# Attention in an audio tower: contexts and scores summed by accumulating transposes

## What was changed

For heads 1 to 3, 98 columns of score products at a time become the stationary operand of an accumulating transpose, so the sum over 16 comes out transposed; ScalarE copies it to SBUF, and two transposes bring it back. All four heads' context products are laid out with one row of 896 columns for each of 14 keys, and accumulating transposes add the keys and give the transposed contexts at once. Weights are divided by their sum before the product. The product of head 1 is split 10 and 4 keys, those of heads 2 and 3 in halves, and VectorE takes half of head 2. The projection has groups of 3, 2 and 2 tiles. The products' buffer moves into memory that the convolution's weights use later, so the copies into those come after the scores.

```diff
-            scores(1)
+            score_columns(1, (0, DH), True)
             values(1)
-            scores(3)
-            contexts(0)
-            contexts(3)
+            scores_back(1)
+            score_columns(2, (0, DH), True)
+            scores_back(2)
+            score_columns(3, QK_HALVES[0], False)
+            contexts((0,), (0, T), False)
+            score_columns(3, QK_HALVES[1], True)
+            residual_and_bias(0)
+            scores_back(3)
+            residual_and_bias(1)
+            for part in range(2):
+                contexts((1, 2), PV_PARTS[1][part], part == 1)
+            contexts((3, 4), PV_PARTS[2][0], False)
+            attention_out(0)
+            contexts((5, 6), PV_PARTS[3][0], False)
+            contexts((3, 4), PV_PARTS[2][1], True)
+            contexts((5, 6), PV_PARTS[3][1], True)
+            residual_and_bias(2)
+            for k in (1, 2):
+                attention_out(k)
...
+            def score_columns(hd, part, last):
+                lo, hi = part
+                for e in range(lo, hi):
+                    for k in range(2):
+                        a = e * SS + k * SH
+                        ins = mm(ps[ST_BANK[hd]][0:SH, k * P:(k + 1) * P], prod[:, QK_SLOT[hd], a:a + SH], ident_s[:],
+                                 start=(e == 0 and k == 0), stop=(e == DH - 1 and k == 1), is_transpose=True)
...
+            def contexts(tiles, part, last):
+                lo, hi = part
+                for i in tiles:
+                    for s in range(lo, hi):
+                        ins = mm(context_columns(i), pv[:, s, i * P:(i + 1) * P], ident_s[:],
+                                 start=(s == 0 and i in (0, 3, 5)), stop=(s == T - 1 and i in (2, 4, 6)), is_transpose=True)
...
 ScalarE
-            for k, m in enumerate((0, 3)):
-                A(wu_h[:, m], raw02[:, k], ACT.Copy).then_inc(S("wu_h_done"), 1)
+            score_rows(1)
             exps(1)
             values(1)
+            score_rows(2)
             exps(2)
+            score_rows(3)
+            A(wu_h[:, 0], raw02[:, 0], ACT.Copy).then_inc(S("wu_h_done"), 1)
             exps(3)
+            A(wu_h[:, 3], raw02[:, 1], ACT.Copy).then_inc(S("wu_h_done"), 1)
...
-            context_rows(0)
+            for k in range(len(LN_GROUPS)):
+                context_rows(k)
             A(wu_h[:, 1], wu12[:, 0], ACT.Copy).then_inc(S("wu_h_done"), 1)
-            context_rows(1)
...
 VectorE
+            normalise_weights(0)
-            for hd in (2, 3):
-                product_qk(V, hd).then_inc(S(f"prod{hd}"), 1)
+            product_qk(V, 2).then_inc(S("prod2"), 1)
             softmax_in(1)
-            denominator(0)
-            score_inner(2)
+            product_qk(V, 3, *QK_HALVES[0]).then_inc(S("prod3"), 1)
+            normalise_weights(1)
             softmax_in(2)
-            denominator(1)
+            product_qk(V, 3, *QK_HALVES[1]).then_inc(S("prod3"), 1)
+            normalise_weights(2)
+            product_pv(V, 2, 0)
             softmax_in(3)
-            denominator(2)
-            product_pv(V, 3).then_inc(S("pv3"), 1)
-            denominator(3)
-            sum_inner(1)
-            for hd in (0, 1):
-                context(hd)
-            sum_inner(2)
-            for hd in (2, 3):
-                context(hd)
+            normalise_weights(3)
+            for part in range(2):
+                product_pv(V, 3, part)
```

More of the change, by code:

```diff
@@ L43 @@
 POOL_QK = (1,)
[L44 to L49, removed]
+E_OUTER = (1, 2, 3)
+QK_SLOT = (0, 1, 2, 0)
+QK_HALVES = ((0, DH // 2), (DH // 2, DH))
+SH = SS // 2
+ST_BANK = {1: 5, 2: 3, 3: 5}
+S_BANK = (4, 6, 0, 4)
+E_BANK = {3: 7}
+PV_PARTS = (((0, T),), ((0, 10), (10, T)), ((0, T // 2), (T // 2, T)), ((0, T // 2), (T // 2, T)))
 ROW_LO = 32
@@ L54 @@
 TILES = [range(0, 4), range(4, NT)]
-O_TILES = [range(0, 3), range(3, NT)]
 LN_GROUPS = [range(0, 3), range(3, 5), range(5, NT)]
+C_BANKS = (6, 2, 3)
+O_BANKS = (0, 1, 2)
 H2_BANKS = (5, 4, 7)
@@ L83 @@
 FILL = (11, 7, 1, 4)
-IDLE_BANK, EPS_BANK, EPS_COL = 0, 6, 256
+IDLE_BANK, EPS_BANK, EPS_COL = 0, 6, 400
 HW = N // 2
@@ L144, in build @@
         wrc1_l = sb("wrc1_l", [P, KRC, D], F32R)
+        front = ExitStack()
+        sb("raw02_room", [P, 2 * 3 * DHID], F32, front)
+        prod = sb("prod", [P, 3, DH * SS], F32, front)
+        front.close()
         raw = sb("raw", [P, KSH * DHID])
@@ L198, in build @@
         qt = sb("qt", [P, HR, RW], F32, att)
-        prod = sb("prod", [P, HR, DH * SS], F32, att)
-        pv = prod
+        pv = sb("pv", [P, T, HR * RW], F32, att)
         es = sb("es", [P, HR, SS], F32, att)
@@ L204, in build @@
         sden = sb("sden", [P, HR, T], F32, att)
-        ctx_s = sb("ctx_s", [P, N], F32, att)
+        sT = sb("sT", [SH, 2, 2 * P], F32, att)
         att.close()
@@ L282, in build @@
         h_t, x1_t, x3_t, on_t, h2_t, z_t, zt_t = (tile_list(t) for t in (h, x1, x3, on, h2, z, zt))
-        o_ps = bank_tiles((0, 1), O_TILES)
+        o_ps = bank_tiles(O_BANKS, LN_GROUPS)
         h2_ps = bank_tiles(H2_BANKS, LN_GROUPS)
@@ L323, in qkv, with context_columns, product_qk @@
             return ps[bank][:, a:a + RW].rearrange("p (s e) -> p s e", e=DH)
-        def head(ap, h):
-            return ap[:, h * RW:(h + 1) * RW].rearrange("p (s e) -> p s e", e=DH)
         def score(h):
             return ps[S_BANK[h]][:, 0:SS]
-        def context_sum(h):
-            return ps[O_BANK[h]][:, 0:RW]
+        def context_columns(i):
+            k = [k for k, tiles in enumerate(LN_GROUPS) if i in tiles][0]
+            col = (i - LN_GROUPS[k][0]) * P
+            return ps[C_BANKS[k]][:, col:col + P]
         def weight(h):
             return (ps[E_BANK[h]][:, 0:SS] if h in E_BANK else es[:, h, :]).rearrange("p (r s) -> p r s", s=T)
-        def product_qk(engine, h):
+        def product_qk(engine, h, lo=0, hi=DH):
             q_ap = qt[:, h, :].rearrange("p (r e) -> p r e", e=DH) if h in POOL_QK else qkv(0, h)
             if h in E_OUTER:
-                k_ap = kt[:, h, :].rearrange("p (e o s) -> p e o s", o=1, s=T).broadcast_to([P, DH, T, T])
-                q_ap = q_ap.rearrange("p r (e o) -> p e r o", o=1).broadcast_to([P, DH, T, T])
-                o_ap = prod[:, h, :].rearrange("p (e r s) -> p e r s", r=T, s=T)
+                k_ap = kt[:, h, :].rearrange("p (e o s) -> p e o s", o=1, s=T)[:, lo:hi].broadcast_to([P, hi - lo, T, T])
+                q_ap = q_ap.rearrange("p r (e o) -> p e r o", o=1)[:, lo:hi].broadcast_to([P, hi - lo, T, T])
+                o_ap = prod[:, QK_SLOT[h], :].rearrange("p (e r s) -> p e r s", r=T, s=T)[:, lo:hi]
             else:
@@ L350, in product_qk, with product_pv @@
                 q_ap = q_ap.rearrange("p r (o e) -> p r o e", o=1).broadcast_to([P, T, T, DH])
-                o_ap = prod[:, h, :].rearrange("p (r s e) -> p r s e", s=T, e=DH)
+                o_ap = prod[:, QK_SLOT[h], :].rearrange("p (r s e) -> p r s e", s=T, e=DH)
             return engine.tensor_tensor(o_ap, q_ap, k_ap, ALU.mult)
[L354 to L364, removed]
+        def product_pv(engine, h, part):
+            lo, hi = PV_PARTS[h][part]
+            e_ap = weight(h).rearrange("p r (s o) -> p s r o", o=1)[:, lo:hi].broadcast_to([P, hi - lo, T, DH])
+            v_ap = vt[:, h, :].rearrange("p (s o e) -> p s o e", o=1, e=DH)[:, lo:hi].broadcast_to([P, hi - lo, T, DH])
+            o_ap = pv[:, lo:hi, h * RW:(h + 1) * RW].rearrange("p s (r e) -> p s r e", e=DH)
+            return engine.tensor_tensor(o_ap, e_ap, v_ap, ALU.mult).then_inc(S(f"pv{h}_{part}"), 1)
         def fetch(engine, queue, hf, k):
@@ L470, in _ @@
             add_weights(0)
[L471 to L477, removed]
+            pool.wait_ge(S("es_done"), 1)
+            pool.wait_ge(S("v_done"), 2)
+            product_pv(pool, 0, 0)
+            pool.wait_ge(S("es_done"), 2)
+            product_pv(pool, 1, 0)
+            pool.wait_ge(S("wu_sum"), 16)
+            add_weights(1)
+            product_pv(pool, 1, 1)
+            pool.wait_ge(S("es_done"), 3)
+            pool.wait_ge(S("v_done"), 4)
+            product_pv(pool, 2, 1)
             pool.wait_ge(S("ld_cst"), 16 * 3)
@@ L626, in _ @@
                 qk(n, 3)
[L628 to L643, removed]
@@ L645, in _ @@
-            pe.wait_ge(S("q_done"), 1)
-            scores(1)
+            def score_columns(hd, part, last):
[5 more added lines that the diff above has]
+                                 start=(e == 0 and k == 0), stop=(e == DH - 1 and k == 1), is_transpose=True)
+                if last:
+                    ins.then_inc(S("sT_mm"), 1)
@@ new lines, in scores_back @@
+            def scores_back(hd):
+                pe.wait_ge(S("sT_done"), hd)
+                for k in range(2):
+                    ins = nc.tensor.transpose(score(hd)[:, k * SH:(k + 1) * SH], sT[:, hd % 2, k * P:(k + 1) * P], ident_s[0:SH, 0:SH])
+                ins.then_inc(S(f"s_mm{hd}"), 1)
```

(130 more changed lines are left out.)

## The program it belongs to

```python
h = tokenise(x)                      # 64 x 14 tokens of 128 numbers
h = h + attention(layernorm(h))      # its own residual and layer norm inside
h = h + ffn(layernorm(h))            # convolutions, ten experts, a shared path

def attention(x):
    Q, K, V = x @ Wq.T + bq, x @ Wk.T + bk, x @ Wv.T + bv
    Q, K, V = (t.reshape(B * H, L, dh) for t in (Q, K, V))   # H = 8, dh = 16, L = 14
    attn = softmax(einsum('bqd,bkd->bqk', Q, K) * dh ** -0.5)
    context = einsum('bqk,bkd->bqd', attn, V).reshape(B, L, D)
    out = context @ Wo.T + bo + x
    return layernorm(out) * gamma + beta
```

## Where the time went without the edit

| what | before |
|---|---|
| median of three runs (lowest to highest) | 158.59 us (158.46 to 158.69) |
| span of the profiled execution | 157.0 us |
| TensorE matmuls, busy | 146.7 us (93%) |
| VectorE, busy | 127.2 us (81%) |
| GpSimd, busy | 88.2 us (56%) |
| ScalarE, busy | 76.6 us (49%) |
| mean granted TensorE clock, share of full speed | 0.989 |

### Its profile

One profiled execution on the slowest core, in us unless ns is written; L12 is line 12 of the kernel. 1 busy time (PEld: TensorE's weight loads), 2 busy tenths in 40 slices (PEclk: granted clock), 3 DMA queues, 4 the chain that ended last, 5 costly groups with the idle time before them and its releaser, 6 DMA issues.

```text
span 157.0 us, 3093 instructions
## 1 busy us (share of the span) xinstructions
PE 146.7 (93%) x1015; PEld 131.9 (84%) x1015; DVE 127.2 (81%) x356; ACT 76.6 (49%) x202; POOL 88.2 (56%) x80
## 2 busy tenths in 40 slices
PE   7999879999998999999999999999999999999950
PEld 2599669999985737889999988999999999979830
DVE  0067999999998989999584568999999999895681
ACT  2314966201017769991222306677777777741030
POOL 3063899999999988004777700056454454570050
PEclk9999999999999999999999999999999999999995
DMA  5999999982990001800794139999998995001503
GB/s 139 332 414 402 249 199 249 208 144 50 185 166 2 2 0 29 175 0 17 258 355 152 53 87 310 403 344 356 295 337 286 341 304 194 34 33 56 199 0 117
DMA packets 19763, 29.35 MB, mean 187 GB/s; under 512 B 4854, under 2 KB 14198, under 8 KB 19748
## 3 DMA queue, kind: packets, MB, share of 16 engines
q1 hardware_dynamic: 16984, 21.69, 44.7%
q0 software_dynamic: 1840, 6.31, 17.1%
q10 hardware_dynamic: 924, 1.17, 2.5%
HBM read 19.94 MB, written 5.28 MB: 161 GB/s over the span
## 4 chain that ended last, share of the span: by engine, by line
PE 80%; DVE 6%; POOL 4%; DMA 3%; ACT 2%; issue 2%; DVEq 0%; POOLq 0%
PE psum L721 17%; PE psum L632 14%; PE psum L749 13%; PE psum L763 12%; PE psum L540 4%; PE psum L871 4%; POOL prod L352 4%; DMA xT_s<-xT 3%; PE psum L563 2%; PE psum L736 2%; DVE stats L1168 2%; PE psum L657 2%; PE psum L804 1%; PE psum L552 1%; PE psum L676 1%
## 5 line engine op out<-in xcount | busy, mean ns | idle before, releaser
L514 POOL DMA_INDIRECT ys_rows<-yb,xid x22 | 21.1, 961 | 25.2 <-ACT yb L1124 25.2
L1114 ACT ACTIVATE wu<-psum,wring 128x128 f32<-128x128 f32 x92 | 26.1, 373 | 11.2 <-PE psum L749 11.2
L1424 DVE SCALAR_TENSOR_TENSOR tb<-psum,wring,wu 128x128 f32<-128x128 f32 x92 | 25.9, 344 | 0.8
L763 PE MATMUL psum<-wring,tb 128*128 128x128 f32 x184 | 24.6, 276 | 0.2 <-DVE tb L1424 0.2
L749 PE MATMUL psum<-xTb,wring 128*128 128x128 f32 x184 | 24.3, 275 | 0.3 <-issue 0.3
L763 PEld LDWEIGHTS psum<-wring,tb 128*128 128x128 f32 x184 | 22.4, 192 | 1.1 <-DVE tb L1424 1.0
L749 PEld LDWEIGHTS psum<-xTb,wring 128*128 128x128 f32 x184 | 22.4, 192 | 0.4 <-issue 0.4
L632 PE MATMUL psum<-prod,ident_s 128*128 128x196 f32 (+1 forms) x120 | 21.6, 341 | 1.1 <-POOL prod L352 1.1
L632 PEld LDWEIGHTS psum<-prod,ident_s 128*128 128x128 f32 x120 | 21.1, 190 | 1.2 <-issue 1.2
L504 POOL DMA_INDIRECT xs_rows<-xT_s,slot x14 | 13.9, 990 | 14.4 <-DVE slot L1357 10.4
L364 POOL TENSOR_TENSOR prod<-es,vt 128x3136 f32<-128x3136 f32 x3 | 19.5, 6490 | 0.2 <-ACT es L992 0.2
(11 more groups left out here) (186 smaller groups left out, 277.9 us busy)
## 6 DMA issues: line engine op xcount, KB each, us to landing
wring<-wexp SPq DMA_DIRECT2D x23, 514.0 KB, 4.9
wu<-raw POOLq DMA_DIRECT2D x2, 1536.0 KB, 11.5
raw<-wsh SPq DMA_DIRECT2D x2, 768.0 KB, 9.3
xs_rows<-zero_s SPq DMA_DIRECT2D x1, 1472.0 KB, 16.7
ys_rows<-zero_s SPq DMA_DIRECT2D x1, 896.0 KB, 18.6
xT_s<-xT SPq DMA_DIRECT2D x2, 384.0 KB, 5.9
wu<-wsh SPq DMA_DIRECT2D x1, 768.0 KB, 7.2
wu<-wu_h POOLq DMA_DIRECT2D x1, 768.0 KB, 5.7
```

The lines of the kernel that those rows point to most:

```text
L514: pool.indirect_dma_start(ys_dram, bass.IndirectOffsetOnAxis(ap=xid[:, j:j + 1], axis=0), yb[:, j % NY, :], None)\
L763: ins = mm(y_ps(j), tb[:, j % NTT, c, :], wring[:, j % NR, W2 + c * P:W2 + (c + 1) * P], start=(c == 0), stop=(c == HC - 1))
L1114: ins = A(eb[:, j % NEB, c, :], ps[U_BANKS[j % NU]][:, c * P:(c + 1) * P], ACT.Exp, bias=wring[:, j % NR, B1 + c:B1 + c + 1])
L1424: ins = V.scalar_tensor_tensor(tb[:, j % NTT, c, :], ps[U_BANKS[j % NU]][:, c * P:(c + 1) * P], wring[:, j % NR, B1 + c:B1 + c + 1], eb[:, ...
```

## Expected

TensorE was taken to bound the stretch from first accumulated score to output projection; the last projection's 0.5 us gain, less the moved weight copy's part, left about 0.3 us: 158.3 us, 8 times in 10 between 156.9 and 160.6 us.

## Measured

Change in run time: +2.0%.

The changed kernel takes 161.53 us (median of 4 runs, 161.17 to 161.70) where the kernel before took 158.53 us in the same session: the ratio is 1.0197, with a 95% interval of 1.0175 to 1.022. It is slower by about 3.0 us. The profiled spans differ by 2.7 us (159.7 against 157.0 us), so the trace shows nearly all of it. TensorE's granted clock was no lower than before: 0.994 of full speed, after 0.989.

The account below looks back on a forecast made before the run.

Parts of the forecast that it names:

- TensorE's work hardly shrinks: TensorE, scores to projection: loses 120 accumulating instructions, about 21.4 us; gains 194 transposes at 0.108 us, about 21.0 us.
- VectorE and GpSimd get slack of some 10 and 3 us: Three sums of 3.37, 3.37 and 3.43 us leave VectorE; four small multiplies and half a product come.
- The last projection ends about 0.5 us earlier: End of TensorE's last projection: near 50.3 us, where it ended at about 50.8 us before.
- The walk through the new order: Following the changed order of work from 23.1 us to the last projection's end, put near 50.3 us.
- The weight copy that moved behind the contexts gives part of it back: ScalarE's 1.49 us copy moves before the normalisation's diagonals; of the 0.5 us gain about 0.3 us are left.
- The strongest way to a slower time: Transposes at a weight load's 0.14 us, or some tenths per TensorE-ScalarE-VectorE hand-over: end near 161 us; chance of slower 0.36.

## Afterwards

### Why the prediction was wrong

The forecast was 158.3 us, a small gain; the kernel took 161.5 us beside 158.5 us for the kernel before. The main cause is one instruction: VectorE's half of head 2's context product reads both inputs from SBUF while GpSimd forms its own products from SBUF. It waits for them and takes 7.30 us instead of 1.79. In the profiles that puts the end about 3.4 us later, against a gain of about 0.5 us that the rest of the change brings.

With GpSimd's products held back until the half was done, the half took 1.79 us and the kernel 157.95 us beside 159.07 us for the kernel before. GpSimd also waited 0.95 us for a DMA there, so that run alone does not show that the kernel's time came from holding GpSimd back. On another chip, where GpSimd had no such wait, the changed kernel took 161.13 us beside 158.96 us for the kernel before. There GpSimd's second part of head 1 was moved ahead of a DMA issue, so that it ran beside the start of the half: the half took 3.20 us with both inputs in SBUF and 1.79 us with one of them read from PSUM, and the kernels 158.36 and 158.38 us.

The Trainium skill, page "SBUF — State Buffer", section "Who interferes with whom", says that a VectorE instruction with two SBUF inputs contends with a GpSimd instruction that reads SBUF, through a pair of ports that the two share under an exclusive lock, and that a VectorE instruction with one SBUF input does not contend. The traces agree: 3.20 against 1.79 us beside the same product.

The kernel before had no VectorE product of this kind with both inputs in SBUF. Its product of head 3, twice as long as the half and with one input in PSUM, took 3.42 us, although GpSimd formed a product from SBUF beside most of it:

```profile
36.33 3.42 DVE L364 TENSOR_TENSOR prod<-psum,vt 128x3136 f32<-128x3136 f32 x1
...
37.42 6.82 POOL L364 TENSOR_TENSOR prod<-es,vt 128x3136 f32<-128x3136 f32 x1
```

Point by point. Times "after the start" are counted from the start of GpSimd's product of head 1's queries and keys, as the first input arrives some tenths earlier or later from run to run:

- **TensorE's work hardly shrinks, at a pace of 0.108 us for a transpose.** Right. 32 score transposes took 3.67 us, of which the last needs 0.27 to end, so (3.67 - 0.27) / 31 = 0.110 us; 42 context transposes took 4.75 us, which gives 0.109 us.
- **VectorE and GpSimd get slack of some 10 and 3 us, as long sums leave VectorE, and four small multiplies and half a product come.** This step failed, in the half product: it was counted without a price of its own and without a wait. Half of the 3.42 us above is about 1.7 us; the half from SBUF took 7.30 us. The 5.5 us of delay fell where there was little slack: the softmax of head 3 stands behind the half in VectorE's order. TensorE then stood idle for 1.41 us for the half itself and 1.48 us for ScalarE's copy of the contexts, which stands behind the last exponential and two weight copies. The last projection ended 36.62 us after the start, and 33.25 us in the kernels without the long wait: 3.37 us later. When the half was made to wait 1.41 us only, nothing was lost: slack there was, but not 5.5 us of it. The 10 us were too much even without the wait: the sums that left make 10.17 us, the work that came has to be taken from them, and VectorE's busy time fell by 6.6 to 7.3 us (127.2 to between 119.9 and 120.6) in the three kernels in which the half took 1.79 us. GpSimd's fell by about 3.5 us there, near the 3 us forecast.
- **The last projection ends about 0.5 us earlier.** Without the wait it ends 33.25 us after the start, where it was 33.80: 0.55 us earlier. As the change stands, 36.62 us. The walk through the new order was sound but for that one duration.
- **The weight copy that moved behind the contexts gives part of it back; 0.3 us are left.** By the spans, from the start on, 0.46 to 0.65 us are left without the wait, more than forecast. The sum missed a gain: VectorE starts the normalisation statistics of the later groups of tiles 1.0 us earlier than before (32.84 against 33.84 us after the start): 0.55 us by the earlier projection, the rest as it need not wait until both groups are projected. Some of that is then given back. In the kernel that reads head 2's values from PSUM the chain that ended last does run through this weight copy, for 1.37 us; how much of the loss is the copy's doing was not run by itself.
- **The strongest way to a slower time: a pace of 0.14 us, or some tenths for each hand-over.** Neither came about; that the kernel did end near 161 us is a coincidence. The kernels without the long wait have the same transposes and, but for one added semaphore and one DMA issue that was moved, the same hand-overs; they took 0.9919 to 0.9973 of the time of the kernel before.

So the redistribution without the long wait is a gain of some tenths of a per cent, and the 3.4 us were lost where two engines read the same memory at the same time.

### What to carry to other kernels

When a product moves to another engine, take its price from a row with its operands in the same places, not only of the same shape; where no row has them, ask which engine runs beside it and what that reads. An instruction that only uses up slack should be checked for what stands behind it in its engine's order. A value that is still in PSUM can be read there instead of from its copy.

### What the runs showed of the hardware

The wait of VectorE's half product was longer than one product of GpSimd. In the changed kernel the half is recorded from 36.05 us, 0.42 us before GpSimd's next product, and still it waited through two of GpSimd's products in a row, the first of which ended near 38.2 us. With GpSimd's second part of head 1 moved ahead of its DMA issue, so that one product lay ahead of the half and an issue behind that product, VectorE got in as soon as that product was done.

In the changed kernel a DMA issue of GpSimd had begun 0.38 us before the half; where the half began 0.6 us before the issue, with GpSimd's products held back, it was not delayed. An issue without a product behind it did not delay VectorE: the multiply of head 0's weights, also from two SBUF inputs, lies inside an issue in the changed kernel (23.65 to 24.01 within 22.81 to 24.29 us) and took 0.36 us, and GpSimd's next product waits for that multiply. Whether the issue keeps the place for products that can follow it, or the recorded starts are too rough to tell who came first, stays open.

A smaller instruction shows a delay too. The multiply of head 2's weights, of the same size, begins in the changed kernel at 35.41 us, while GpSimd's first part of head 1 still runs (to about 35.7 us), and took 0.54 us instead of 0.36.

The delay goes the other way too: GpSimd's copy of 14 columns, 0.70 us in the kernel before, took 2.22 us in the changed kernel and ended within 0.1 us of VectorE's half.
